# Transpose banks rotated across heads, a spin on TensorE at the start, and work placed anew at the seams of a gated cross-attention and expert block

### Which function is being tuned?

```python
# x (4, 1024, 512), ctx (4, 1024, 512), 16 heads of 32, position_bias (1, 16, 1024, 1024)
def attn(x_q, x_kv):
    q = x_q @ W_q
    k, v = split(x_kv @ W_kv)
    a = einsum('bhqd,bhkd->bhqk', q, k) + position_bias
    a = softmax(a / 32 ** -0.5)
    return einsum('bhqk,bhkd->bhqd', a, v) @ W_proj

def ffn(x):                                     # 8 experts, D_FF 2048, one expert per batch row
    e = argmax(x.mean(axis=1) @ Wr + br)
    return relu(x @ W1[e] + b1[e]) @ W2[e] + b2[e]

x = x + tanh(g_xattn) * attn(layernorm(x), ctx)
x = x + tanh(g_ffn) * ffn(layernorm(x))
```

### Which lines change?

The turn of the three banks goes on over heads. So the loops run over three heads per turn, with two heads ahead of the loop and two behind it. TensorE starts with 36 transposes of the identity into a bank that nobody reads then. In the first tile, the moments of x are taken earlier, its norm is put between the residues of the keys, and the transposes stand behind the first and the second product of the values. At the end of the attention the last transposes and the output products and projections are interleaved anew. The first expert's weights and z are loaded and split earlier, in pieces. The transposes of the last z stand behind the expert's second chunk rather than around its first.

```diff
@@ -49,6 +49,17 @@
     body(0)
     with eng.Fori(1, n - 1) as i:
         body(i)
+    body(n - 1)
+
+
+def by_threes(eng, n, body):
+
+    body(0)
+    body(1)
+    with eng.Fori(0, (n - 4) // 3) as i:
+        for k in range(3):
+            body(3 * i + (2 + k), (2 + k) % 3)
+    body(n - 2)
     body(n - 1)
 
 
@@ -224,9 +235,9 @@
 
             return bank[:, 2 * (j % 2):2 * (j % 2) + 2, :].rearrange("p a n -> p (a n)")
 
-        def pT_bank(j, half):
-
-            return 4 + (2 * j + half) % 3
+        def pT_bank(h3, j, half):
+
+            return 4 + (2 * TILES * h3 + 2 * j + half) % 3
 
         Y_BANK, Z2T_BANK, H_BANK = 7, 4, 6
         ROUTE_BANK = (7, 7, 7, 4)
@@ -352,10 +363,9 @@
             load_y(1, 0, 1)
             load_x(0, 0, 0)
             load_x(1, 0, 1)
-            for t in range(2, NT - 1):
+            for t in range(2, NT - 2):
                 load_y(t, t // HB, t % HB)
                 load_x(t, t // HB, t % HB)
-            load_y(NT - 1, B - 1, HB - 1)
 
             def load_w(e, t, f):
                 slot = f % NW
@@ -385,7 +395,9 @@
             for f in range(NW):
                 load_w(first_expert, 0, f)
             load_b1(first_expert, 0)
-            load_x(NT - 1, B - 1, HB - 1)
+            for t in range(NT - 2, NT):
+                load_y(t, t // HB, t % HB)
+                load_x(t, t // HB, t % HB)
 
             def expert_loads(b):
                 first = isinstance(b, int) and b == 0
@@ -560,13 +572,14 @@
                         store(k_scr, t, b, u, CT - 1, CT - 1)
                         act.wait_ge(wq_loaded, 16)
                         copy(wq_hi[:, :, :], wq_raw[:, :, :]).then_inc(wq_hi_ready, 1)
-                        for j in range(TT - 1):
-                            take_v(t, u, j)
+                        take_v(t, u, 0)
                         take_z(t, 0)
                         take_z(t, 1)
-                        take_v(t, u, TT - 1)
+                        take_v(t, u, 1)
                         take_z(t, 2)
                         take_z(t, 3)
+                        take_v(t, u, 2)
+                        take_v(t, u, 3)
                     else:
                         take_z(t, 0)
                         store(k_scr, t, b, u, CT - 1, CT - 1)
...
@@ -623,13 +636,14 @@
                     act.dma_start(y_scr[b, q, bass.ds(h * DH, DH), :], y_stage[DH * q:DH * q + DH, slot, :]
                                   ).then_inc(y_stored[slot], 16)
 
-            def heads(h):
+            def heads(h, h3=None):
+                h3 = h % 3 if h3 is None else h3
                 for j in range(TILES):
                     n = TILES * h + j
                     b, qt = j // NQ, j % NQ
                     if not (isinstance(h, int) and n < LAG):
                         exponent(n, j)
-                    copy_half(h, j)
+                    copy_half(h, h3, j)
                     if not (isinstance(h, int) and h == 0 and b < 2):
                         if qt == 3:
                             take_output(B * h + b - 2, b % 2)
...
@@ -696,8 +710,11 @@
                 for ct in range(CT):
                     take_z2(t, ct)
                 store_z2(t)
-                if t == NT - 3:
+                if t == NT - 4:
                     split_hi(0, 0)
+                    for f in range(2):
+                        act.wait_ge(w_loaded[f], 32)
+                        copy(w_hi[:, f, :, :], w_raw[:, f, :, :]).then_inc(w_hi_ready, 1)
 
             def hidden(n, b, f):
                 b1 = b1_sb[:, bass.ds(b, 1), f:f + 1].rearrange("p a f -> p (a f)")
@@ -724,11 +741,12 @@
                     begin = isinstance(t, int) and t == 0
                     for f in range(NF):
                         hidden(NF * t + f, b, f)
-                        if begin and f == 1:
-
-                            for ct in range(CT):
-                                take_z2(NT - 1, ct)
-                            store_z2(NT - 1)
+                        if begin and f in (2, 3):
+
+                            take_z2(NT - 1, 2 * (f - 2))
+                            take_z2(NT - 1, 2 * (f - 2) + 1)
+                            if f == 3:
+                                store_z2(NT - 1)
                         if f == 2 and not begin:
                             store_result(t - 1, (u + 1) % HB)
                         if f == NF // 2 and not (is_last(b, B) and u == HB - 1):
...
@@ -762,6 +780,8 @@
                 dve.wait_ge(moments_ready, t + 1)
                 wait_count(dve, rstd_ready, t)
                 dve.tensor_scalar(var_eps[:, :], moments[:, :, 1], EPS, None, ALU.add).then_inc(eps_added, 1)
+
+            def normalise_x(t, u):
                 dve.wait_ge(rstd_ready, t + 1)
                 wait_count(dve, zT_ready, CT * t)
                 for j in range(TT):
@@ -798,18 +818,21 @@
                 dve.wait_ge(wv_hi_ready, ct + 1)
                 dve.tensor_tensor(wkv_lo[:, ct, D:2 * D], wkv_raw[:, ct, D:2 * D], raw(wkv_hi[:, ct, D:2 * D]),
                                   ALU.subtract).then_inc(wv_lo_ready, 1)
+            measure_x(0, 0, 0)
 
             def qkv(b):
                 for u in range(HB):
                     t = HB * b + u
+                    first = isinstance(b, int) and t == 0
                     for i in range(CT):
+                        if first and i == 2:
+                            normalise_x(0, 0)
                         take_lo(t, i, i)
-                    if isinstance(b, int) and t == 0:
-                        prepare_x(0, 0, 0)
-                        dve.wait_ge(wq_hi_ready, 1)
-                        dve.tensor_tensor(wq_lo[:, :, :], wq_raw[:, :, :], raw(wq_hi[:, :, :]), ALU.subtract
-                                          ).then_inc(wq_lo_ready, 1)
                     for ct in range(CT):
+                        if first and ct == 2:
+                            dve.wait_ge(wq_hi_ready, 1)
+                            dve.tensor_tensor(wq_lo[:, :, :], wq_raw[:, :, :], raw(wq_hi[:, :, :]), ALU.subtract
+                                              ).then_inc(wq_lo_ready, 1)
                         dve.wait_ge(z_hi_ready, CT * t + ct + 1)
                         dve.tensor_tensor(z_lo[:, ct, :], bank[:, ct % 2, :], raw(z_hi[:, ct, :]),
                                           ALU.subtract).then_inc(z_lo_ready, 1)
...
@@ -890,6 +915,20 @@
                 dve.max(best[:, b, :], route[:, b, :]).then_inc(best_ready, 1)
                 dve.wait_ge(best_ready, b + 1)
                 dve.max_index(experts[:, b, :], best[:, b, :], route[:, b, :]).then_inc(expert_ready, 1)
+
+            def first_piece(i):
+
+                if i < CT:
+                    dve.wait_ge(z4_hi_ready, 1)
+                    last = dve.tensor_tensor(zT[0][:, 1, i, :], z_in[:, i, :], raw(zT[0][:, 0, i, :]), ALU.subtract)
+                    if i == CT - 1:
+                        last.then_inc(z4_lo_ready, 1)
+                else:
+                    f, l = (i - CT) // 2, i % 2
+                    dve.wait_ge(w_hi_ready, f + 1)
+                    last = dve.tensor_tensor(w_lo[:, f, l, :], w_raw[:, f, l, :], raw(w_hi[:, f, l, :]), ALU.subtract)
+                    if l:
+                        last.then_inc(w_lo_ready, 1)
 
             dve.wait_ge(gate_ready, 1)
             for t in range(NT):
@@ -906,6 +945,9 @@
                     if j:
                         dve.wait_ge(x1_ready, TT * t + j)
                         dve.bn_stats(stats[:, j - 1, :], x1[:, u, j - 1, :]).then_inc(stats3_ready, 1)
+                    piece = 3 * (t - (NT - 3)) + j
+                    if j < TT - 1 and 0 <= piece < CT + 4:
+                        first_piece(piece)
                 dve.wait_ge(x1_ready, TT * (t + 1))
                 dve.bn_stats(stats[:, TT - 1, :], x1[:, u, TT - 1, :]).then_inc(stats3_ready, 1)
                 dve.wait_ge(stats3_ready, TT * (t + 1))
@@ -919,10 +961,6 @@
                 dve.tensor_scalar(var_eps[:, :], moments[:, :, 1], EPS, None, ALU.add).then_inc(eps3_added, 1)
                 if t and t % 2 == 0:
                     add_route(b - 1)
-                if t == NT - 2:
-                    split_z(0, 0)
-                    split_chunk(0, 0, 1)
-                    split_chunk(1, 1, 1)
 
             dve.wait_ge(gate4_ready, 1)
 
@@ -938,9 +976,9 @@
                         if not (is_last(b, B) and u == HB - 1 and f >= NF - 2):
                             f2 = (f + 2) % NF
                             split_chunk(n + 2, f2, (NF // NW) * (t + (f + 2) // NF) + f2 // NW + 1)
-                        if begin and f == 2:
+                        if begin and f == 4:
                             add_route(B - 1)
-                        if begin and f == 4:
+                        if begin and f == 6:
                             choose(B - 1)
                         if f == NF // 2 + 1 and not (is_last(b, B) and u == HB - 1):
```

(80 more changed lines are left out.)

### Where does the old version spend its time?

One profiled execution on the slowest core, in us unless ns is written; L12 is line 12 of the kernel. 1 busy time (PEld: TensorE's weight loads), 2 busy tenths in 40 slices (PEclk: granted clock), 3 DMA queues, 4 the chain that ended last, 5 costly groups with the idle time before them and its releaser, 6 DMA issues.

```text
span 2129.7 us, 42445 instructions
## 1 busy us (share of the span) xinstructions
PE 2075.4 (97%) x14112; PEld 1605.0 (75%) x14112; DVE 1491.6 (70%) x2312; ACT 1188.3 (56%) x2083; POOL 929.3 (44%) x894
## 2 busy tenths in 40 slices
PE   8998999999999999999999999989999999999999
PEld 6886876767767776767767766878888887888887
DVE  6443459999999999999999995454556644556554
ACT  3222258888888898888889894322222221222222
POOL 1111227777777777777777775660101101011010
PEclk9999999999999999999999999999999999999999
DMA  8577366645555654555565434973434434344241
GB/s 285 208 249 248 131 220 185 167 121 137 156 161 147 177 159 120 140 158 157 154 175 158 115 101 158 318 300 99 156 109 146 158 100 145 111 146 162 98 132 60
DMA packets 163397, 342.03 MB, mean 161 GB/s; under 512 B 19442, under 2 KB 52210, under 8 KB 161266
## 3 DMA queue, kind: packets, MB, share of 16 engines
q1 hardware_dynamic: 115714, 265.39, 41.1%
q10 hardware_dynamic: 47600, 75.52, 10.0%
HBM read 265.34 MB, written 75.50 MB: 160 GB/s over the span
## 4 chain that ended last, share of the span: by engine, by line
PE 91%; issue 3%; DVE 2%; ACT 2%; DMA 1%; POOL 1%; ACTq 0%; DVEq 0%; SPq 0%; POOLq 0%
PE bank L1049 22%; PE bank L1163 16%; PE bank L1178 16%; PE bank L1060 12%; PE bank L979 11%; PE bank L967 9%; PE bank L1099 4%; DMA q_scr<-qk_out 1%; ACT xs L547 1%; PE bank L1126 1%; ACT probsT L513 1%; POOL z L486 1%; PE bank L1014 1%; PE bank L990 1%; DVE xs L784 0%
## 5 line engine op out<-in xcount | busy, mean ns | idle before, releaser
L784 DVE CUSTOM_DVE_ANT_0 xs<-bank,bias_sb 128x1024 f32<-128x1024 f32 x512 | 624.2, 1219 | 72.4 <-PE bank L979 72.4
L547 ACT ACTIVATE xs<-xs,exp_bias 128x1024 f32<-128x1024 f32 x512 | 588.7, 1150 | 110.5 <-DVE exp_bias L784 105.8
L454 POOL TENSOR_SCALAR xs<-xs,inv_sum 128x1024 f32<-128x1024 f32 x512 | 570.5, 1127 | 41.4 <-POOL inv_sum L450 38.2
L1049 PEld LDWEIGHTS bank<-ident,xs 128*128 128x128 f32 x4096 | 457.8, 141 | 164.1 <-POOL xs L454 84.8
L1049 PE MATMUL bank<-ident,xs 128*128 128x128 f32 x4096 | 546.1, 276 | 20.1 <-ACT probsT L513 15.7
L708 ACT ACTIVATE h_full<-bank,b_sb 128x512 f32<-128x512 f32 x128 | 88.2, 689 | 521.4 <-PE bank L1163 521.4
L979 PE MATMUL bank<-pack 128*128 128x512 f32 x1024 | 363.8, 436 | 2.4 <-DVE qk_out L774 2.4
L844 DVE COPY probsT<-bank 128x512 f32<-128x512 f32 x512 | 351.3, 686 | 20.5 <-PE bank L1049 20.4
L1163 PE MATMUL bank<-zT_u,w_hi 128*128 128x512 f32 x1024 | 317.3, 391 | 3.2 <-issue 3.0
L936 DVE TENSOR_TENSOR h_lo<-h_full,h_hi 128x512 fp32r<-128x512 f32 x128 | 95.9, 749 | 309.4 <-ACT h_hi L711 309.3
L513 ACT ACTIVATE probsT<-bank 128x512 f32<-128x512 f32 x512 | 297.2, 580 | 9.3 <-PE bank L1049 9.3
(11 more groups left out here) (99 smaller groups left out, 2190.2 us busy)
## 6 DMA issues: line engine op xcount, KB each, us to landing
bias_sb<-bias SPq DMA_DIRECT2D x128, 512.0 KB, 5.5
pack<-q_scr SPq DMA_DIRECT2D x128, 256.0 KB, 4.8
pack<-k_scr SPq DMA_DIRECT2D x128, 256.0 KB, 5.3
w_raw<-W1c SPq DMA_DIRECT2D x128, 256.0 KB, 2.7
w_raw<-W SPq DMA_DIRECT2D x128, 256.0 KB, 2.9
k_scr<-qk_out ACTq DMA_DIRECT2D x32, 512.0 KB, 3.5
q_scr<-qk_out ACTq DMA_DIRECT2D x32, 512.0 KB, 7.3
xin<-x SPq DMA_DIRECT2D x8, 1024.0 KB, 6.7
```

The source lines that it names most:

```text
L454: pool.tensor_scalar(xs[:, k, :], xs[:, k, :], inv_sum[:, k:k + 1], 0.0, ALU.mult, ALU.add).then_inc(normalised, 1)
L547: act.activation(xs[:, i, :], xs[:, i, :], ACT.Exp, bias=exp_bias[:, i:i + 1], scale=-1.0, accum_out=row_sum[:, i:i + 1]).then_inc(exp_rea ...
L784: dve.tensor_tensor_reduce(out=xs[:, j % NX, :], in0=scores_bank(j), in1=bias_sb[:, qt, :], scale=-INV_SCALE, scalar=3.4e38, op0=ALU.add, ...
L1049: last = pe.transpose(bank[:, pT_bank(j, half), k * P:(k + 1) * P], xs[:, j % NX, kt * P:(kt + 1) * P], ident[:, :])
```

### How fast was the old version?

| | before |
|---|---|
| device time, median of 3 (range) | 2132.41 us (2130.2 to 2134.21) |
| the profiled execution: time, span | 2131.51 us, 2129.7 us |
| TensorE, VectorE, ScalarE, GpSimd busy | 97%, 70%, 56%, 44% |
| share of TensorE in the chain that ended last | 91% |
| first stage, attention, rest (by the first and last transposes of the attention) | 0 to 304 us, 304 to 1306 us, to 2130 us |
| between head changes (368 to 404 us): TensorE, VectorE, ScalarE, GpSimd busy | 36.00, 33.72, 32.04, 26.30 of 36 us |
| instructions | 42445 |

### What happened to the run time?

Change in run time: +0.6%.

The changed kernel took 2143.07 us (median of 4 runs, 2140.85 to 2145.75), the one before 2131.3 us beside it. The ratio is 1.006 with a 95% interval of 1.0048 to 1.0072: it became 0.6% slower. The profiled execution has a span of 2140.2 us against 2129.7 us.

A forecast was written before the change was run, and what follows sets the result against it. TensorE, busy 97% of the span, was taken as the bound. Gains of 14 + 2.5 + 7 + 1 + 1 + 1.6 + 1 = 28 us from 2132.4 gave 2104, taken as 2105 us, range 2099 to 2115.

The forecast's parts named there:

- fewer loop turns may give 1 us: Loops over heads: fewer turns were claimed to save perhaps 1 us.
- Stops for instructions: Loop body three times as long: engines stop 3 us in each of 16 heads, giving 2152 us; slower, chance 0.03.
- The rotation of the banks: Attention, head changes: TensorE's 0.94 us waits for ScalarE's copy go at fifteen head changes, 14 us.
- The expert's early start: Before the expert: VectorE's pieces are spread, so the 2.97 us wait for z gets perhaps 1 us shorter.
- The last z's transposes behind the expert's second chunk: Before the expert: ready expert work fills TensorE's 5.15 us wait for GpSimd's z and replaces slow work behind it, 7 us.
- The earlier wait for GpSimd's z: Before the expert: TensorE's 2.97 us wait for the z before the last stays, perhaps 1 us shorter.
- The start: Start of the kernel: TensorE warmed, net 1 us, and the first tile's stop for z removed, 1.6 us in the sum.
- The spin: Kernel start: 36 transposes warm TensorE until about 8 us, past 6.61 where real work could begin; net gain 1 us.
- The stop of 1.67 us ahead of the first queries: First tile: TensorE's stop for the tile's z was to go, counted as 1.6 us.
- The end of the attention: End of the attention: two transposes' waits, 1.94 us and a shorter one, are filled with output products, 2.5 us.

### Why was the prediction wrong?

2105 us was forecast, with a range up to 2115 us; 2143.07 us was measured. The sum had 28 us of gains, and the traces and the runs show most of them. What failed is the step "fewer loop turns may give 1 us": the three jumps back of the longer loop cost 29.6 us. The gain that was forecast from the expert's early loads and splits failed too: they cost the projection about 12 us.

- **Main cause: three jumps back over a body that is too long to stay with the engine cost 29.6 us.** The kernel before loops over one head. Once its body had been fetched, its trace has no instruction packet from 420 to 1230 us, over 12 jumps back. With three heads per turn the attention fetches all the time, 1.68 MB from 420 to 1290 us against 0.10 MB, and at each of the three jumps back TensorE stops for 7.4 us, with the granted clock at about half (0.52 from 605 to 609 us) behind it. The long loop alone, put into the kernel before, made it 2158.38 us against 2131.18; two heads per turn (five jumps) 2178.53 against 2127.82; and all heads written out, in the changed kernel, brought 2143.07 down to 2113.47 us. The loops of TensorE, VectorE and ScalarE were always lengthened together; that the missing code is TensorE's is read from the traces, where it stops first, waiting for nothing, and the other two wait for it. The forecast took the number of turns for the cost and did not ask if a turn was free because its code was still there. Stops for instructions were named as the strongest way to a slower kernel, 3 us in each of 16 heads, 48 us in all. The kind was right; but no run shows the 3 us per head, the stops came once per jump and not per head (three of 7.4 us), their cost was 29.6 us, and a chance of 0.03 was too small.
- The Trainium skill ("Runtime: NRT & Kernel Launch", section "Instruction fetch mechanics") says that TensorE's instruction store holds 128 KiB, that code is fetched one block of 16 KiB after the other, and that a taken branch to code outside of the current window of two blocks stalls for a fetch. The traces agree in the block (80 KB in 5 packets on one queue for a head that runs straight) and in the stall. They differ in the window: a head of five such blocks was jumped back over 12 times from 420 to 1230 us without a packet or a stop, so more than two blocks were held. As an estimate from the Trainium skill's 128 KiB, 80 KB would fit and the 160 KB of two heads would not, if that queue is TensorE's, which no row names.
- **The rotation of the banks: right.** The wait of 0.94 us at each head change was forecast to be worth 14 us in all. The waits for ScalarE's copies fell from 15.7 to 1.8 us, and the kernel without loops is 14.5 us faster than the one with the old banks and the loop over one head (13.5 us from the first to the last score in their traces).
- **The expert's early start: missed, about 12 us lost.** The forecast had the spread of VectorE's pieces as a gain of perhaps 1 us. In the changed kernel's trace the seventh tile's y, asked for behind 3 MB of z and weights, takes 17.68 us to land, and TensorE waits 6.1 us. With these loads alone put back the kernel took 2140.08 us, for then z was late and VectorE's pieces waited for it. With loads and splits all put back, in the kernel without loops over heads, 2113.47 became 2101.2 us, and the stretch from the projection's long run to the first expert matmul fell from 112.8 to 99.9 us. In each of the two orders that were run with the early splits, one load came late and an engine waited for it in its program order. The splits alone were not put back, so their share by themselves stays open.
- **The last z's transposes behind the expert's second chunk: right in kind, too small in size.** 7 us were forecast for TensorE's wait of 5.15 us for GpSimd's z and the slow work behind it. From the first expert matmul to the end the traces differ by 12.5 us. Of these, 3.0 us are no part of the forecast: a stop of TensorE by issue at 1774 us in the kernel before, 4 us behind the expert loop's jump back at 1770.1 us, which the changed kernel doesn't have. The kernel before fetches the loop's body anew in that turn (9 packets of 16 KB on one instruction queue from 1771 to 1950 us), the changed one fetches nothing there (1787 to 1960 us). Which edit made it so was not isolated. The earlier wait for GpSimd's z, of 2.97 us, was to be perhaps 1 us shorter. That did not come: this z took 3.91 us on GpSimd instead of the 7.84 us of the kernel before, but it began late, as all of the projection did, and TensorE waited 3.8 us for it.
- **The start: in part right, its total not shown.** 2.6 us were forecast for the spin and the first tile's order. The first score comes 2.9 us earlier in this pair of traces (285.1 against 288.0 us), but at 285.3 us in the kernel before with the long loop alone, whose start is unchanged, and at 288.4 us in the changed kernel with the old attention. The spin by itself did its part: it ran from 1.50 us, the first real matmul began at 6.94 instead of 6.61 us, and at 0.23 us per matmul from there on the twelfth began at 9.53 instead of 11.44 us, 1.9 us where 1 us was forecast. The stop of 1.67 us ahead of the first queries, which was to go, came back as one of 1.42 us at 26.9 us, where the transposes now wait for z's residue.
- **The end of the attention: 2.5 us forecast, 1.9 us measured** from the last score to the run of projections. New waits there (1.8 us for an output's copy behind ScalarE's rounding of y, 0.7 us for a weight's residue) stand beside it in the trace.

With no loop over heads and without the expert's early start the kernel takes 2101.2 us, 26.6 us less than the kernel before beside it (2127.82 us), where 28 us were summed up. That the totals lie so close is in part luck: the expert's part gave 12.5 us instead of 7 to 8, and the start's 2.6 us are not confirmed.

### What carries over to other kernels?

Before a loop body is made longer, see whether the instruction queues are silent in the loop: if they are, its code is held, and a longer body may lose that, at about 10 us per jump back in this kernel. Then either keep the body short or write the loop out, for straight code was fetched here without a stop of TensorE. When work is started early, follow each load that moves, ask which load lands later for it, and see what stands behind the waiter in its engine's program order.

### What did the runs show of the hardware that was not expected?

- A body of one head (80 KB of fetches on one queue, about 1235 instructions of TensorE) loops without any fetch from 420 to 1230 us, and one of two or three heads is fetched anew in each turn. The turn of the expert's loop lies between, with 1613 instructions of TensorE: it is fetched anew, with a stop of 3.0 us, in the kernel before and not in the changed one. So at this size the number of instructions alone does not decide; what does was not tested. The stop of TensorE at the jump back was 5.4 us (two heads), 5.9 us (three heads, old banks) and 7.4 us (three heads, changed kernel). Why they differ was not isolated. The DMA engines were full in each kind (share 1.02, 1.03 and 1.04 in the first such stop), so how long a stop would be with idle ones stays open too.
- A long loop fetches more than no loop: 1.68 MB from 420 to 1290 us with three heads per turn, 1.30 MB from 420 to 1270 us written out.
- At the very start TensorE's first matmuls took 0.43 us each and later ones 0.23 us, while the profile's granted clock read 1.00 for both (6.6 to 11.4 us and 11.4 to 16 us in the kernel before). Later, behind an idle time, slow matmuls do show in it (0.62 from 1424 to 1428.5 us in the kernel before). With 36 transposes of the identity ahead, the first real matmuls ran at 0.23 us from 6.94 us on.
